# One 896-column GELU and one 896-column weighting for each pair of images

## The diff under test

PSUM banks 0 and 1 become one tensor z, banks 2 and 3 one tensor cb. GELU waits for both images' layer 1 and takes them in one instruction of 2 x 448 columns; the weighting waits for that one GELU and for both spreads and is one instruction as well. In VectorE's order it stands where the first image's weighting stood; the second one's place is dropped. The semaphores h_done and s_done count pairs now.

```diff
@@ -257,7 +257,10 @@
         cs = sb("cs", [TP, 2, NT * 2, C], BF16)
         ct = sb("ct", [KP, 2, CH], BF16)
 
-        bank = [ctx.enter_context(nc.psum_tensor(f"bank{i}", [128, 512], F32)) for i in range(8)]
+        z = ctx.enter_context(nc.psum_tensor("z", [128, 2, 512], F32))
+        cb = ctx.enter_context(nc.psum_tensor("cb", [128, 2, 512], F32))
+        bank = [z[:, 0, :], z[:, 1, :], cb[:, 0, :], cb[:, 1, :]]
+        bank += [ctx.enter_context(nc.psum_tensor(f"bank{i}", [128, 512], F32)) for i in range(4, 8)]
         z_b, cb_b, acc_b, y_b, bc_b, misc_b = bank[0:2], bank[2:4], bank[4], bank[5], bank[6], bank[7]
         R_PICK, B_PICK = EP * 128, EP * 128 + 2 * C
         spread_f = hid[0:KP, 0:2, :].rearrange("p a n -> p (a n)")[:, 0:EP * 128 + 2 * 128]
@@ -707,7 +710,7 @@
 
             def layer1(e, k, m):
 
-                n = 8 * (7 * e.n + k) + 2 * m
+                n = 4 * (7 * e.n + k) + m
                 if peeled(n) and n == 0:
                     pe.wait_ge(sq_done, CENT)
                     pe.wait_ge(stat_done, MAG)
@@ -738,7 +741,7 @@
                     for q in range(2):
                         for i in range(2):
                             pe.matmul(rows[i], b2s[:, q, i, :], ct[:, (e.r + k) % 2, :], start=(q == 0), stop=False)
-                pe.wait_ge(s_done, 8 * g + 2 * m + 2)
+                pe.wait_ge(s_done, 4 * g + m + 1)
                 for i in range(2):
                     mm = pe.matmul(rows[i], w2s[:, m, :], hs[:, 2 * (m % 2) + i, :], start=False, stop=(m == EP - 1))
                 mm.then_inc(l2_done, 1)
@@ -897,12 +900,11 @@
                                      ACT.Copy).then_inc(ct_done, 1)
 
             def gelu(e, k, m):
-                n = 8 * (7 * e.n + k) + 2 * m
-                for i in range(2):
-                    act.wait_ge(z_ps, n + i + 1)
-                    wait(act, s_done, n + i - 3)
-                    nc.scalar.activation(hid[:, 2 * (m % 2) + i, :], z_b[i][:, :CH], ACT.Gelu,
-                                         bias=b1s[:, m:m + 1]).then_inc(h_done, 1)
+                n = 4 * (7 * e.n + k) + m
+                act.wait_ge(z_ps, 2 * n + 2)
+                wait(act, s_done, n - 1)
+                nc.scalar.activation(hid[:, 2 * (m % 2):2 * (m % 2) + 2, :], z[:, :, 0:CH], ACT.Gelu,
+                                     bias=b1s[:, m:m + 1]).then_inc(h_done, 1)
 
             def step(tau):
                 for j in range(NCH):
@@ -1169,15 +1171,15 @@
                 wait(dve, t1_done, g - NCH + 1)
                 nc.vector.tensor_tensor(u[:, k, :], rstd_bank(g - NORM)[:, :CH], xc2[:, k, :], ALU.mult).then_inc(u_done, 1)
 
-            def weigh(e, k, m, i):
+            def weigh(e, k, m):
 
                 g = 7 * e.n + k
-                n = 8 * g + 2 * m + i
-                h = 2 * (m % 2) + i
+                n = 4 * g + m
+                h = slice(2 * (m % 2), 2 * (m % 2) + 2)
                 dve.wait_ge(h_done, n + 1)
-                dve.wait_ge(cb_ps, n + 1)
-                wait(dve, l2_done, 4 * g + m - 1)
-                nc.vector.tensor_tensor(hs[:, h, :], cb_b[i][:, :CH], hid[:, h, :], ALU.mult).then_inc(s_done, 1)
+                dve.wait_ge(cb_ps, 2 * n + 2)
+                wait(dve, l2_done, n - 1)
+                nc.vector.tensor_tensor(hs[:, h, :], cb[:, :, 0:CH], hid[:, h, :], ALU.mult).then_inc(s_done, 1)
 
             def result(e, k):
                 g = 7 * e.n + k
@@ -1261,9 +1263,9 @@
 
             def step(tau):
                 for j in range(NCH):
-                    def weighed(m, i):
+                    def weighed(m):
                         if tau.live():
-                            weigh(tau, j, m, i)
+                            weigh(tau, j, m)
 
                     def first_half(*steps_of):
                         for n in steps_of:
@@ -1285,10 +1287,9 @@
                     if boxed:
                         take_box(tau + BOX_AHEAD)
                     second_half(1)
-                    weighed(0, 0)
+                    weighed(0)
                     on(tau, j, RSTD, take_variance)
                     second_half(2)
-                    weighed(0, 1)
                     on(tau, j, RSTD, halve)
                     second_half(3)
                     on(tau, j, DONE, result)
@@ -1297,20 +1298,18 @@
                     second_half(4)
                     first_half(1)
                     second_half(5)
-                    weighed(1, 0)
+                    weighed(1)
                     first_half(2)
                     box_step(1)
-                    weighed(1, 1)
                     box_step(2)
                     second_half(6)
                     on(tau, j, CONV, gate)
                     first_half(3)
                     second_half(7)
-                    weighed(2, 0)
+                    weighed(2)
                     first_half(4)
                     second_half(8)
                     box_step(3)
-                    weighed(2, 1)
                     first_half(5)
                     second_half(9)
                     box_step(4)
@@ -1319,11 +1318,10 @@
                     first_half(6)
                     second_half(10)
                     rstd_step(2)
-                    weighed(3, 0)
+                    weighed(3)
                     rstd_step(3)
                     first_half(7)
                     second_half(11)
-                    weighed(3, 1)
                     rstd_step(4)
                     first_half(8)
 
```

## What the kernel has to compute

```python
def _ln_c(v): ...                       # normalise over the 64 channels
def conv_ref(x):                        # binarised 3x3 convolution
    xn = batchnorm(x); m = mean(|xn|, channels)
    y = conv(sign(xn), sign(W)) + b
    return relu(y * box3x3(m) * alpha)
def _moe(tokens):                       # 8 experts, the best 2 of each token
    logits = tokens @ router_w.T
    combine = top2(softmax(logits))     # routing weights, normalised
    out = tokens
    for e in range(8):
        h = gelu(tokens @ w1[e] + b1[e])
        out = out + combine[:, e:e+1] * (h @ w2[e] + b2[e])
    return out
x = x + conv_ref(_ln_c(x))              # x: 32 x 64 x 56 x 56
t = to_tokens(x); t = t + _moe(_ln_t(t)); return from_tokens(t)
```

## The kernel as it stood

| what | before |
|---|---|
| time, median of 3 runs (lowest to highest) | 1751.74 us (1751.25 to 1752.19) |
| the profiled execution: its own time, its span | 1754.4 us, 1752.6 us |
| TensorE busy, share of the span | 1665.3 us, 95% |
| VectorE, ScalarE, GpSimd busy | 78%, 65%, 39% |
| weighting, L1180: 896 instructions of 128x448 | 618 ns mean; idle before them 205.6 us |
| GELU, L904: 896 instructions of 128x448 | 631 ns mean; idle before them 280.1 us |
| spread of beta and rstd, L506: 448 matmuls of 448 columns | 371 ns mean; TensorE idle before them 11.1 us |
| shortest instructions of VectorE and ScalarE, 112x8 (L1149, L884) | 0.16 us, 0.21 us |
| granted TensorE clock, 350 to 1752 us | 1.00 |
| TensorE busy, 700 to 1000 us | 291.96 of 300 us |

### Profiler output for the unedited kernel

How to read it: one execution, slowest core, us unless ns; L and a number is a source line. 1 busy time by engine, 2 the same in 40 slices (tenths; PEclk the granted TensorE clock), 3 DMA queues, 4 the chain that set the end, 5 groups by cost and what they waited for, 6 DMA issues and landing times.

```text
span 1752.6 us, 44184 instructions
## 1 busy us (share of the span) xinstructions
PE 1665.3 (95%) x10257; PEld 640.2 (37%) x10257; DVE 1375.5 (78%) x4983; ACT 1140.8 (65%) x2111; POOL 687.9 (39%) x2180
## 2 busy tenths in 40 slices
PE   6999949799999999999999999999999999999998
PEld 2333313233333333333333333333333333333332
DVE  3888842788888887888878887888788888888886
ACT  4666636567676766666767666767666667656554
POOL 2444402644444443444434443444344444444310
PEclk8999957899999999999999999999999999999999
DMA  5888645322222222122222222222222221110000
GB/s 161 250 257 256 228 150 164 92 91 60 89 60 79 70 70 78 55 85 66 82 66 81 70 81 67 81 71 81 67 82 69 81 71 59 39 43 17 22 23 27
DMA packets 98724, 159.56 MB, mean 91 GB/s; under 512 B 17808, under 2 KB 89984, under 8 KB 98464
## 3 DMA queue, kind: packets, MB, share of 16 engines
q1 hardware_dynamic: 97440, 155.83, 28.6%
q10 hardware_dynamic: 1024, 0.85, 0.2%
HBM read 78.64 MB, written 51.38 MB: 74 GB/s over the span
## 4 chain that ended last, share of the span: by engine, by line
PE 78%; issue 8%; POOL 5%; DVE 5%; ACT 2%; SPq 1%; POOLq 1%; DVEq 0%; DMA 0%; ACTq 0%
PE bank L718 23%; PE bank L743 19%; PE bank L648 7%; PE bank L491 7%; PE bank L729 5%; PE bank L685 5%; PE bank L506 4%; PE bank L498 4%; PE bank L740 2%; POOL rtz L1343 1%; POOL rtz L1344 1%; PE bank L704 1%; POOL rtz L1342 1%; POOL prt L1345 1%; ACT hid L904 1%
## 5 line engine op out<-in xcount | busy, mean ns | idle before, releaser
L1180 DVE TENSOR_TENSOR hs<-bank,hid 128x448 f32<-128x448 f32 x896 | 552.6, 618 | 205.6 <-ACT hid L904 203.0
L904 ACT ACTIVATE hid<-bank,b1s 128x448 f32<-128x448 f32 x896 | 519.5, 631 | 280.1 <-PE bank L718 279.9
L718 PE MATMUL bank<-u,w1s 64*128 64x448 f32 x1792 | 459.0, 589 | 9.5 <-issue 5.0
L743 PE MATMUL bank<-hs,w2s 128*64 128x448 f32 x1792 | 426.6, 552 | 0.8 <-DVE hs L1180 0.8
L1342 POOL TENSOR_TENSOR rtz<-rt 112x8 f32<-112x8 f32 x336 | 67.8, 202 | 424.7 <-DVE rt L1161 406.6
L718 PEld LDWEIGHTS bank<-u,w1s 64*128 64x128 f32 x1792 | 135.1, 185 | 222.0 <-ACT hid L904 161.1
L1398 POOL TENSOR_TENSOR x1t<-x1t,u 128x448 f32<-128x448 f32 x112 | 133.6, 1193 | 174.2 <-DVE u L1170 174.2
L743 PEld LDWEIGHTS bank<-hs,w2s 128*64 128x64 f32 x1792 | 112.3, 136 | 154.6 <-issue 126.5
L729 PE MATMUL bank<-ct,spread 64*128 64x448 bf16 x896 | 160.1, 350 | 7.2 <-DVE hs L1180 6.2
L860 ACT ACTIVATE yr<-bank,par 128x448 f32<-128x448 f32 x112 | 81.1, 724 | 115.5 <-PE bank L648 115.4
L491 PE MATMUL bank<-vt,img_mean 128*32 128x448 f32 x448 | 146.2, 579 | 6.6 <-ACT vt L853 5.1
(11 more groups left out here) (131 smaller groups left out, 2597.7 us busy)
## 6 DMA issues: line engine op xcount, KB each, us to landing
xs<-sg SPq DMA_DIRECT2D x448, 58.0 KB, 2.0
v_scratch<-x1t SPq DMA_DIRECT2D x112, 224.0 KB, 2.9
out_dram<-ob SPq DMA_DIRECT2D x112, 224.0 KB, 2.0
vt<-v_scratch SPq DMA_DIRECT2D x16, 896.0 KB, 5.6
xin<-in_x_dram SPq DMA_DIRECT2D x16, 896.0 KB, 4.7
xin<-in_x_dram SPq DMA_DIRECT2D x56, 224.0 KB, 3.7
xs<-in_x_dram SPq DMA_DIRECT2D x56, 224.0 KB, 3.4
vt<-v_scratch SPq DMA_DIRECT2D x16, 672.0 KB, 4.4
```

The lines of the kernel that those rows point to most:

```text
L718: pe.matmul(z_b[i][:, :CH], w1s[rows, m * 128:(m + 1) * 128], u[rows, k, :], start=True, stop=True).then_inc(z_ps, 1)
L743: mm = pe.matmul(rows[i], w2s[:, m, :], hs[:, 2 * (m % 2) + i, :], start=False, stop=(m == EP - 1))
L904: nc.scalar.activation(hid[:, 2 * (m % 2) + i, :], z_b[i][:, :CH], ACT.Gelu, bias=b1s[:, m:m + 1]).then_inc(h_done, 1)
L1180: nc.vector.tensor_tensor(hs[:, h, :], cb_b[i][:, :CH], hid[:, h, :], ALU.mult).then_inc(s_done, 1)
```

## Expected

The prediction took TensorE, a chain of almost only matmuls, to bound the stage. A gate 0.38 us later in 102 slots costs 39 us, plus a microsecond or two in the last ten: 1792 us, range 1774 to 1812.

## On the chip

The edit cost 2.9% of the run time.

| | before | after |
|---|---|---|
| time, median (lowest to highest) | 1751.49 us (1750.32 to 1752.19, 4 runs) | 1802.99 us (1796.98 to 1804.18, 4 runs) |
| ratio, 95% interval | | 1.0288 (1.0264 to 1.0311) |
| span of the profiled execution | 1752.6 us | 1801.5 us |
| TensorE busy | 1665.3 us, 95% | 1663.3 us, 92% |
| VectorE, ScalarE busy | 1375.5, 1140.8 us | 1358.3, 1083.5 us |

The change made the kernel 2.9% slower, 51.5 us. ScalarE and VectorE are both busy for less time than before; TensorE has the same 10257 matmul instructions, and it waits more. The costliest groups of the page after; the last numbers of a row are the idle time of the engine ahead of the group and what ended most of it.

The account below looks back on a forecast made before the run.

Parts of the forecast that it names:

- The gate has no slack, so its delay is TensorE's: At the second L506 (spread_rstd): its matmuls refill the PSUM bank the gate L1142 reads first; whatever delays the gate delays TensorE.
- The strongest way to the other side: Gap before L506 is issue time, gate usually ends some tenths earlier: delay absorbed, about 1750 us; chance within 0.2% was 0.09.
- Merging GELU brings no earlier start of the weighting: GELU to weighting: GELU done 0.08 us earlier, but VectorE gets its first half at 1.12 us instead of 0.67.
- The gate starts 0.38 us later: VectorE's gate: starts 1.12 + 1.0 + 0.27 = 2.39 us after the GELU instead of 2.01.
- 0.38 us in each of 102 slots, 39 us: Gate and GELU are both live in 102 of 112 slots; 102 x 0.38 = 39 us lost.
- The routing weights' spread can just bear the later weighting: Weights matmul behind layer 1: the weighting ends 0.25 to 0.3 us later, which that matmul can just bear.
- A microsecond or two in the last ten slots: The last ten slots, outside the 102 with gate and GELU both live: a microsecond or two more may come.
- Nothing else: the sum has no further term: Whole kernel: only the 39 us and a microsecond or two in the last ten slots were counted, giving 1792 us.

## Afterwards

### Why the direction and the mechanism were right, and the sum short

The main cause of the measured outcome, 1751.5 to 1803.0 us, is a handover that came later. In each slot TensorE refills one PSUM bank which VectorE's gate must read first, and the gate stands behind round 1's weighting in VectorE's order. With two GELUs and two weightings, VectorE weights the first image while ScalarE works on the second. With one of each, the two engines take turns. The gate then starts 2.48 us after GELU instead of 2.00, and TensorE, which waited 0.10 us there before, stands still for 0.52 us. Moved ahead of the weighting in the changed kernel, the gate gave back 35.1 of the 51.5 us (1767.9 us); two GELUs and two weightings again in round 1 alone gave back 33.7 (1769.3 us); and the gate moved back by two short instructions in the kernel before, with nothing merged, cost 23 us (1774.0 us).

The gate is not all of it. Moved in the same way in the kernel before, it gained 6 us there too (1745.5 us). So with the gate first in both, merging still costs 22.3 us (1745.5 to 1767.9): in the profiled executions 5 us in the 93 ordinary slots, 11 in the two slots at each of the four turns of the program's loop, and 4 in the last ten slots. That part is the long instructions' own, whatever the gate's place.

Point by point:

- *The gate has no slack, so its delay is TensorE's.* Right. A gate 0.28 us later, alone, made the median slot 0.24 us longer, from 12.56 to 12.80 us. The strongest way to the other side, a gate that ends some tenths early and absorbs the delay, is thereby out.
- *Merging GELU brings no earlier start of the weighting.* Right, and sharper than it was put. The merged GELU was predicted at 1.08 us (the estimate's own terms, 0.631 and 0.43, add up to 1.06) and took 1.007, against 1.16 for the pair. Yet VectorE began 1.21 us after GELU's start, where 1.12 was predicted; behind the unmerged pair a merged weighting began after 1.19 us. So the shorter GELU gave VectorE nothing.
- *The gate starts 0.38 us later.* Measured 0.47 in the slot that was read, the handover's 0.09 us being the difference. As the wait before the change was 0.10 us and is 0.52 now, TensorE lost 0.42 us there.
- *0.38 us in each of 102 slots, 39 us.* The 93 ordinary slots, those neither at a turn of the loop nor among the last ten, lost 34.7 us, 0.37 each. The size per slot was met, but partly by luck: the gate came 0.47 us later and not 0.38, and some 0.1 us of that did not reach the length of the slot. Where it went was not followed.
- *The routing weights' spread can just bear the later weighting.* Right: TensorE waited 7.8 us for it in all, 7.2 before.
- *A microsecond or two in the last ten slots.* Mis-sized: 4.8 us.
- *Nothing else: the sum has no further term.* This is the step that failed. The eight slots around the four turns of the program's loop lost 11.7 us; 8 x 0.37, 3 us, would be the gate's part, which the 102 slots include, and the other 8.7 us the prediction did not have at all. With these and 3 us of the last ten slots missing, the sum came to 1792 us, 11 us under the measured time.

The excess at the loop turns goes with the merged weighting and not with the gate. The eight slots took 125 to 129 us in the four kernels that merge the weighting in most or all rounds: the changed one, the same with the gate first, the same with round 1 in two, and the one with the weighting alone merged. They took 116 to 118 us in the three where nothing is merged (the kernel before, and the same with the gate earlier or later), and 121 with only GELU merged, where every slot is longer by 0.7 us anyway. One turn in the kernel before, two lines of VectorE and two of TensorE (L1188 is the addition that frees layer 2's bank, L729 the spread of the routing weights, L740 layer 2's bias):

```profile
700.45 0.23 DVE L1235 TENSOR_TENSOR key<-key,rank 112x64 f32<-112x64 f32 x1 [5.09 <-issue]
...
702.28 0.62 DVE L1188 TENSOR_TENSOR ob<-bank,x1t 128x448 f32<-128x448 f32 x1
```

```profile
702.14 0.36 PE L729 MATMUL bank<-ct,spread 64*128 64x448 bf16 x2 [1.71 <-DVE hs L1180]
...
702.95 0.57 PE L740 MATMUL bank<-ct,b2s 128*64 128x448 bf16 x4
```

The changed kernel's timeline at the same turn, first VectorE, then TensorE (L1182 is the weighting, L1190 the addition, L732 the spread of the routing weights, L743 layer 2's bias, L746 layer 2, L721 layer 1):

```profile
702.33 0.22 DVE L1225 TENSOR_TENSOR key<-gap,top 112x64 f32<-112x64 f32 x1
707.48 0.23 DVE L1237 TENSOR_TENSOR key<-key,rank 112x64 f32<-112x64 f32 x1 [4.94 <-issue]
707.78 1.09 DVE L1182 TENSOR_TENSOR hs<-cb,hid 128x896 f32<-128x896 f32 x1
...
709.74 0.17 DVE L1157 TENSOR_SCALAR rti<-var 112x8 int32<-112x8 int32 x1 [0.67 <-issue]
...
710.33 0.62 DVE L1190 TENSOR_TENSOR ob<-bank,x1t 128x448 f32<-128x448 f32 x1 [0.22 <-issue]
```

```profile
708.93 0.36 PE L732 MATMUL cb<-ct,spread 64*128 64x448 bf16 x2 [1.34 <-DVE hs L1182]
709.23 0.54 PE L509 MATMUL bank<-ct,spread 128*64 128x448 bf16 x2
711.01 0.96 PE L743 MATMUL bank<-ct,b2s 128*64 128x448 bf16 x4 [1.24 <-DVE ob L1190]
711.75 1.71 PE L746 MATMUL bank<-hs,w2s 128*64 128x448 f32 x4
713.39 1.87 PE L721 MATMUL z<-u,w1s 64*128 64x448 f32 x4
```

VectorE stops for 4.94 us at the turn, as it did before the change (5.09 us); TensorE's wait for the weighting behind that stop is 1.34 us here against 1.71 us, and over the four turns 5.9 against 5.0 us. But VectorE then stops twice more, for 0.67 and 0.22 us, ahead of the addition L1190 which frees layer 2's bank, and TensorE waits another 1.24 us. That second wait is there at all four turns, 4.9 us together, and in none of the kernel before. Behind two of the turns TensorE's matmuls also run slow (the next part tells of the clock): there the second slot of the turn is 2.5 and 1.5 us longer than before the change, at the other two turns by less than 0.1 us. These two terms, 4.9 and about 4 us, are as much as the 8.7 us that the sum lacked at the turns. Why VectorE stops again with the merged order was not tried, and so stays open, as does the split of the last ten slots' 4.8 us.

The rule by which such a change should gain is in the Trainium skill, "VectorE: DVE Perf Modes", section "The TRN2 errata — SBUF-src ops pay a fixed extra latency per instruction": a large tile pays a fixed latency once, where small ones pay it each. The trace agrees on durations (1092 ns for one weighting, 2 x 618 for two). The shorter durations did not help the time here, because what they saved lay on engines that wait, and the price, a later handover, on the path of TensorE, which is busy for 92% of the span.

### What to carry to other kernels

Ahead of merging two instructions of a pipeline, ask when its first half is handed on now, and what stands behind the consumer in its engine's order. If that next thing feeds the bounding engine with no slack, the merge costs the lost overlap in every such round, however much busy time it saves. A cure to try is the order: moving the one instruction that has the deadline ahead of the long one gave back two thirds of the loss here, though not all of it.

### What the runs showed of the hardware

- GELU's cost on ScalarE grows less than in proportion: 631 ns for 448 columns, 1007 for 896 over two PSUM banks. The merged one's result reached VectorE 0.20 us after its recorded end, the second of an unmerged pair's 0.03 us after, in the kernel that merges the weighting alone (1006.99 against 1005.80 + 1.16). The reason for that difference was not tried.
- VectorE's next instruction begins about 0.08 us ahead of the recorded end of the one before: the 1.09 us weighting that starts at 1022.83 us in the changed kernel is followed at 1023.84, so rates have to be read from start to start.
- At each of the four turns of the loop VectorE stops for 4.3 to 5.1 us in the kernel before and for 4.9 to 5.3 us in the changed one. The Trainium skill, "Runtime: NRT & Kernel Launch", section "Instruction fetch mechanics", says that a taken branch whose target is outside the current window of instructions must fetch it first; the trace shows the stops with no wait that the profile can name, which fits, and no run here isolates it.
- After TensorE's waits at one turn of the changed kernel (1.34 and 1.24 us), its granted clock was 0.61 on average from 709 to 715 us, between its levels of 2.4 and 1.2 GHz, and layer 1's four matmuls took 1.87 us instead of 1.02. At the same turn of the kernel before, with 1.71 us of waiting ahead of the weighting's spread and no second wait, the clock stayed at 1.00. At the changed kernel's second turn it was 0.57 from 901 to 905 us, after waits of 1.32 and 1.22 us; at the fourth it stayed at 1.00 from 1277 to 1286 us, with waits of 1.96 and 1.22 us. Why it falls at some turns and not at others is open. The windows of the kernel after (us, then busy time and count of TensorE's matmuls, its weight loads, VectorE, ScalarE and GpSimd, granted clock, DMA share, GB/s):

```profile
705.00:709.00 4.00, 2.66 (x22) 1.01 (x18) 1.44 (x4) 2.79 (x5) 0.00 (x0) 1.00 0.01 2
709.00:715.00 6.00, 4.76 (x16) 1.56 (x18) 3.72 (x16) 0.32 (x1) 2.62 (x13) 0.61 0.23 69
715.00:720.00 5.00, 5.00 (x34) 1.73 (x30) 3.25 (x9) 3.04 (x5) 1.91 (x2) 0.78 0.55 153
```
